# Adding q's rotary products on Pool, with a new order in the scan's tile and in the experts' groups

**Profile.** How to read it: one execution, slowest core, us unless ns; L and a number is a source line. 1 busy time by engine, 2 the same in 40 slices (tenths; PEclk the granted TensorE clock), 3 DMA queues, 4 the chain that set the end, 5 groups by cost and what they waited for, 6 DMA issues and landing times. The chain is left out here.

```text
span 1672.5 us, 32897 instructions
## 1 busy us (share of the span) xinstructions
PE 1503.3 (90%) x10332; PEld 928.0 (55%) x10332; DVE 1229.3 (74%) x2727; ACT 879.1 (53%) x2103; POOL 882.4 (53%) x939
## 2 busy tenths in 40 slices
PE   3489999999979779999999979899999978898985
PEld 1256666666644346666666654365555556675754
DVE  4578888888856468889888865556667685777754
ACT  1467777777742257777777752323333433343433
POOL 3468887888831168878888741124324443333410
PEclk9799999999989899999999989979999999999998
DMA  4010110111010001101110023000000000000001
GB/s 132 6 30 21 23 28 16 28 28 28 20 56 0 20 20 26 27 16 28 28 28 19 23 71 95 0 0 1 0 0 1 0 1 1 1 2 0 0 1 51
DMA packets 35683, 36.60 MB, mean 22 GB/s; under 512 B 6207, under 2 KB 25750, under 8 KB 35606
## 3 DMA queue, kind: packets, MB, share of 16 engines
q1 hardware_dynamic: 35606, 35.64, 8.4%
HBM read 14.66 MB, written 2.10 MB: 10 GB/s over the span
## 5 line engine op out<-in xcount | busy, mean ns | idle before, releaser
L986 ACT ACTIVATE scratch<-bank,big,scratch 128x128 f32<-128x128 f32 x512 | 229.1, 459 | 70.4 <-DVE big L1300 70.4
L711 POOL TENSOR_TENSOR scratch<-scratch,pow_half 128x8 f32<-128x8 f32 x128 | 212.1, 1657 | 10.8 <-POOL scratch L707 0.3
L738 POOL TENSOR_TENSOR big<-big 128x512 f32 (+1 forms) x128 | 163.1, 1274 | 24.2 <-DVE big L1318 13.1
L1775 PE MATMUL bank<-scratch 128*128 128x512 f32 x256 | 133.9, 627 | 26.1 <-DMA scratch<-big 16.9
L1148 ACT ACTIVATE scratch<-bank,scratch 128x512 f32<-128x512 f32 x128 | 82.0, 684 | 139.3 <-PE bank L2145 117.8
L1311 DVE TENSOR_TENSOR_SCAN big<-big,bank 128x512 f32<-128x512 f32 x128 | 152.9, 1195 | 2.3
L2145 PEld LDWEIGHTS bank<-scratch 128*128 128x128 f32 x1024 | 124.3, 194 | 28.2 <-issue 24.4
L1675 DVE SCALAR_TENSOR_TENSOR rot_raw<-bank,scratch,rot_raw 128x128 f32<-128x128 f32 x256 | 71.4, 341 | 91.2 <-PE bank L2145 91.1
L1841 PE MATMUL bank<-big,scratch 128*128 (+1 forms) x256 | 131.9, 597 | 0.0
L1892 PE MATMUL bank<-big,scratch 128*128 (+1 forms) x256 | 131.3, 595 | 0.3 <-DVE big L1318 0.3
L2136 PE MATMUL bank<-scratch 128*128 128x512 f32 x256 | 126.3, 628 | 3.6 <-ACT scratch L1148 2.2
(11 more groups left out here) (253 smaller groups left out, 3337.6 us busy)
## 6 DMA issues: line engine op xcount, KB each, us to landing
scratch<-scratch SPq DMA_DIRECT2D x112, 128.0 KB, 2.3
big<-in_L_attn_x SPq DMA_DIRECT2D x16, 256.0 KB, 4.4
scratch<-in_L_attn_W SPq DMA_DIRECT2D x4, 512.0 KB
scratch<-big SPq DMA_DIRECT2D x16, 128.0 KB, 2.3
out<-scratch SPq DMA_DIRECT2D x4, 512.0 KB, 3.2
scratch<-big SPq DMA_DIRECT2D x16, 127.8 KB, 2.3
scratch<-in_L_ffn_wqkv SPq DMA_DIRECT2D x2, 768.0 KB
scratch<-in_L_attn_h_w SPq DMA_DIRECT2D x4, 256.0 KB
```

The costliest lines, as they stand in the source:

```text
L711: pool.tensor_tensor(rnorm[:, m % 2, h8], sumsq_c[:, h8], pow_half[:, 0:HEADS], ALU.pow).then_inc(rnorm_done.sem, 1)
L738: pool.tensor_tensor(batch(y_all, b), batch(y_all, b), ch[:, s % 2], ALU.add).then_inc(y_added.sem, 1)
L986: ins = act.activation(probs[:, eo, r], bank[4 + eo][:, r * KEYS:(r + 1) * KEYS], ACT.Exp, scale=rnorm[:, m % 2, HEADS + h:HEADS + h + 1], ...
L1775: pe.matmul(bank[w][:, :], hpad[:, WIN + t * P:WIN + (t + 1) * P], wqkv[:, w], start=True, stop=True).then_inc(proj_filled.sem, 1)
```

**Starting point.**

| what | value |
|---|---|
| time, median of 3 runs | 1672.29 us (1669.83 to 1676.05) |
| profiled execution: own time, span | 1674.26 us, 1672.5 us |
| granted TensorE clock, mean | 0.958 of full speed |
| busy over the span: PE, DVE, ACT, Pool | 1503.3, 1229.3, 879.1, 882.4 us |
| 150 to 580 us (first layer's tiles and the start of its feed-forward): PE, DVE, ACT, Pool busy of 430 us | 409.24, 344.21, 267.94, 275.46 us |
| 716 to 1140 us (second layer's tiles, and what stands around them): PE, DVE, ACT, Pool busy of 424 us | 404.97, 326.68, 243.91, 249.49 us |
| 1420 to 1675 us (experts' groups and the end): PE, DVE, ACT, Pool busy of 255 us | 208.94, 165.86, 98.13, 68.33 us |

**Computes.**

```python
x = L0_attn_x                                   # 8 x 512 x 128
xn = layernorm(x)
s = scan(xn)          # h = Abar_t*h + B_t*u_t ; y_t = sum(C_t*h), 16 states
g = silu(local_attention_net(xn))               # 2 layers, 8 heads of 64, window 64
x = x + s * g
...
# one layer of local_attention_net
q, k = l2norm(q) * qs, l2norm(k) * ksc
q = q * cos * scale + rotate_half(q) * sin * scale   # two products and their sum
k = k * cos / scale + rotate_half(k) * sin / scale
attn = softmax(mask(q @ k.T)); x = x + (attn @ v) @ wo; x = x + feed_forward(x)
...
# the experts' half of the second block: 16 heads of 8, then the experts
attn = softmax(scores) @ v ; x1 = x + attn @ out_proj
rp = softmax(layernorm(x1) @ router_w.T); gates = top2(rp)
y = sum over e of gates[e] * (gelu(hn2 @ w1[e]) @ w2[e]) ; x1 + y
```

**Change tried.** In the scan's tile Pool adds q's two products (`sum_q`) and TensorE turns the sum with four transposes. The calls of a tile stand in a new order on TensorE, ACT, DVE and Pool; Pool's additions of the scan's output are done one tile later, between the other steps; squares and their sums are split into k's and q's. In the experts' groups DVE does the attention's sums before the gates; the first group has an order of its own, one step later.

```diff
# Pool
+                def sum_q(it, m):
+                    pool.wait_ge(q_rotary_parts.sem, q_rotary_parts.at(it, m + 1))
+                    pool.tensor_tensor(rot_q[:, 0], rot_q[:, 0], rot_q[:, 1], ALU.add).then_inc(q_rotated.sem, 1)
                     for m in range(MT):
-                        if m + 1 < MT or nxt:
+                        if ahead:
                             rsqrt(it, m + 1, 0)
+                        if behind:
+                            add_y(it, of, 2 * m - 2)
+                        if ahead:
                             rotate_k(it, m + 1)
+                        if behind:
+                            add_y(it, of, 2 * m - 1)
+                        if ahead:
+                            sum_q(it, m + 1)
                             rsqrt(it, m + 1, 1)
-                        add_y(2 * m)
-                        add_y(2 * m + 1)
# ACT, the tile
-                        copy_k(m)
-                        decay(it, b, 2 * m)
+                        if ahead:
+                            square(it, m + 1, 0)
+                        if behind:
+                            copy_probs(it, ring, 1)
                         copy_q(m)
-                        if behind:
-                            copy_probs(it, [ring[0] - 1], 1)
                         if ahead:
-                            square(it, m + 1)
+                            from_turn_bank(it, ring, vals[:, (m + 1) % MT], bank[2][:, :])
                         decay(it, b, 2 * m + 1)
+                        if ahead:
+                            decay(it, b, 2 * m + 2)
                         softmax(m, 0, (0, 1, 2, 3))
                         if ahead:
-                            from_turn_bank(it, ring, vals[:, (m + 1) % MT], bank[2][:, :])
+                            square(it, m + 1, 1)
                         if behind:
                             copy_oT(it, ring, m - 1)
                         softmax(m, 1, (0, 1))
+                        if ahead:
+                            copy_k(it, m + 1)
                         copy_probs(it, ring, 0)
                         softmax(m, 1, (2, 3))
# DVE, the tile
+                        if ahead:
+                            sum_squares(it, m + 1, 0)
                         scan_in(2 * m)
+                        scan(2 * m)
                         if m >= 2 or prev:
                             residual(it, b, m - 2)
-                        if behind:
-                            invert_sums(it, m - 1)
-                        scan(2 * m)
-                        if ahead:
-                            sum_squares(it, m + 1)
-                        maxima(m, 0)
                         if ahead:
                             norm_k(it, m + 1)
                         if behind:
+                            invert_sums(it, m - 1)
+                        maxima(m, 0)
+                        scan_out(2 * m)
+                        if behind:
                             normalise(it, m - 1)
-                        scan_out(2 * m)
                         maxima(m, 1)
                         scan_in(2 * m + 1)
-                        scan(2 * m + 1)
                         if ahead:
                             rotate_q(it, m + 1)
+                            sum_squares(it, m + 1, 1)
+                        scan(2 * m + 1)
                         scan_out(2 * m + 1)
# TensorE, the tile
                     for r in range(PAIRS):
-                        if w:
-                            ins = pe.transpose(bank[1][:, r * P:(r + 1) * P], rot_k[:, 0, r * P:(r + 1) * P], ident[:])
-                        else:
-                            for part in range(2):
-                                ins = pe.matmul(bank[0][:, r * P:(r + 1) * P], rot_q[:, part, r * P:(r + 1) * P], ident[:],
-                                                start=(part == 0), stop=(part == 1), is_transpose=True)
+                        ins = pe.transpose(bank[w][:, r * P:(r + 1) * P], t[:, 0, r * P:(r + 1) * P], ident[:])
...
                             project(it, m + 1, 1)
-                            project(it, m + 1, 0)
+                        turn_qk(it, m, 0)
+                        if behind:
+                            copied[1] = turn_probs(it, ring, m - 1, 1)
+                        scan_b(it, b, 2 * m)
+                        scan_c(2 * m)
+                        if ahead:
+                            values(it, ring, (m + 1) % MT)
                         scores(m)
                         if behind:
                             weigh(it, copied[0], m - 1, 0)
                             weigh(it, copied[1], m - 1, 1)
                         if ahead:
-                            values(it, ring, (m + 1) % MT)
-                        scan_c(2 * m)
+                            project(it, m + 1, 0)
                         scan_b(it, b, 2 * m + 1)
                         if behind:
                             o_turned = turn_o(it, ring, m - 1)
                         scan_c(2 * m + 1)
+                        if ahead:
+                            turn_qk(it, m + 1, 1)
                         copied[0] = turn_probs(it, ring, m, 0)
                         if behind:
                             out_projection(it, o_turned, m - 1)
-                        if ahead:
-                            turn_qk(it, m + 1, 1)
-                            scan_b(it, b, 2 * m + 2)
-                        copied[1] = turn_probs(it, ring, m, 1)
-                        if ahead:
-                            turn_qk(it, m + 1, 0)
# DVE, the experts' groups (step 1; in the first group 4 before, 5 after; the first group's own order is left out here)
-                    if pos and e == step + 1:
-                        sum_qk(m + 1, h, own[0:2])
-                    if pos and e == step + 2:
-                        sum_qk(m + 1, h, own[2:4])
-                        score_max(m + 1, h)
-                    if ahead and e == min(step + 5, EXP - 1):
-                        router_gates(g + 1, 1 - h)
-                        if pos:
-                            score_sum(m + 1, h)
-                    if pos and e == EXP - 1:
-                        sum_pv(m + 1, h, own)
-                        attention_out(m + 1, h)
+                        if pos and e == step - 1:
+                            sum_qk(m + 1, h, own[0:1])
+                        if pos and e == step:
+                            sum_qk(m + 1, h, own[1:2])
+                        if pos and e == step + 1:
+                            sum_qk(m + 1, h, own[2:4])
+                            score_max(m + 1, h)
+                        if pos and e == step + 4:
+                            score_sum(m + 1, h)
+                        if pos and e == step + 5:
+                            sum_pv(m + 1, h, own)
+                        if pos and e == EXP - 1:
+                            attention_out(m + 1, h)
+                        if ahead and e == (EXP - 1 if pos else step + 5):
+                            router_gates(g + 1, 1 - h)
```

More of the change, by code:

```diff
@@ L369, in build @@
         q_rotary_parts = count("q_rotary_parts", TU)
+        q_rotated = count("q_rotated", TU)
         k_rotary_parts = count("k_rotary_parts", TU, True)
@@ L494, in build @@
         e_stored = count("e_stored", 1, True)
-        STEP, FIRST_STEP = 1, 4
+        STEP, FIRST_STEP = 1, 5
         TAIL_E = 6
@@ L730, in _, with add_y @@
                 rotate_k(it0, 0)
+                sum_q(it0, 0)
                 rsqrt(it0, 0, 1)
                 meet(pool, "pool", l * 3 + 3)
+                def add_y(it, b, s):
+                    pool.wait_ge(scan_ch_done.sem, scan_ch_done.at(it, s + 1))
+                    wait_alone(pool, y_added.sem, y_added.at(it, s))
+                    pool.tensor_tensor(batch(y_all, b), batch(y_all, b), ch[:, s % 2], ALU.add).then_inc(y_added.sem, 1)
                 def turn(b, it, prev, nxt):
[L735 to L738, removed]
                     for m in range(MT):
-                        if m + 1 < MT or nxt:
+                        behind = m or prev
+                        ahead = m + 1 < MT or nxt
+                        of = b if m else b - 1
+                        if ahead:
                             rsqrt(it, m + 1, 0)
+                        if behind:
+                            add_y(it, of, 2 * m - 2)
+                        if ahead:
                             rotate_k(it, m + 1)
+                        if behind:
+                            add_y(it, of, 2 * m - 1)
+                        if ahead:
+                            sum_q(it, m + 1)
                             rsqrt(it, m + 1, 1)
-                        add_y(2 * m)
-                        add_y(2 * m + 1)
                 turn(0, it0, False, True)
@@ L752, in _ @@
                 turn(NB - 1, it_last, True, False)
+                add_y(it_last, NB - 1, 2 * MT - 2)
+                add_y(it_last, NB - 1, 2 * MT - 1)
```

(118 more changed lines are left out.)

**Predicted.** TensorE was taken to bound the scan. From 1672 us, 19 us were subtracted for the tiles and 10 us for the experts' groups, giving 1643 us, range 1620 to 1675 us.

**Effect.** Change in run time: -1.1%.

The kernel after the change took 1654.76 us (median of 4 runs, 1653.74 to 1656.69) against 1673.93 us before on the same chip: ratio 0.9886, interval 0.9866 to 0.9906. That is 19 us faster, inside the stated range. The gain did not come from where most of it was expected.

| stretch | before, us | after, us | difference |
|---|---|---|---|
| layer 1: first projection to last output projection | 412.6 | 418.0 | +5.4 |
| layer 2: the same | 412.6 | 418.3 | +5.7 |
| last `w3` product to the last expert's addition | 307.8 | 278.2 | -29.6 |
| all the rest | 539.5 | 537.8 | -1.7 |
| span | 1672.5 | 1652.3 | -20.2 |

What follows compares the result with a forecast made beforehand.

Steps and rivals of the forecast that it cites:

- -19 us for the tiles: Scan tiles: 0.3 of the 0.44 us saved on TensorE per tile comes through, about 19 us over 64 tiles.
- -10 us for the groups: Experts' groups: 10 of the 22 us that TensorE waits for the staged attention are gained.
- TensorE bounds the tile, and four transposes in place of eight matmuls free it: Scan tiles: TensorE, busy 409 of 430 us, sets the pace; halving q's turning saves 0.44 us per tile, 28 us in all.
- the forecast 11.8 us: Scan tile: the time TensorE would need per tile after the change, against 12.25 us between tile starts before.
- Of the 0.44 us per tile 0.3 come through, 19 us over 64 tiles: Scan tiles: some friction expected, so 0.3 of TensorE's 0.44 us saving per tile remains, about 19 us.
- three cycles: Scan tile: TensorE 11.8 us, Pool 11.3 us, k's loop about 11.1 us plus part of an add, within half a microsecond.
- Pool has about 11.3 us of work and fits under TensorE: Scan tile: Pool's work grows from about 10.0 to 11.3 us by one 1.27 us add, under TensorE's 11.8 us.
- Pool's hole of 0.99 us before k's product: Scan tile: Pool idled 0.99 us before the k product; the scan's add would fill that in the new order.
- The case that was named as the way to a slower kernel: Scan tiles: Pool keeps two waits, period 13.2 us, 61 us more, total 1723 us; slower by over 0.5% given 0.12.
- TensorE waited 22 us in the groups for the attention that DVE and Pool prepare; 10 of them were counted as gained: Experts' groups: DVE's sums one expert earlier, gates behind them, start the attention chain sooner; 10 of 22.2 us gained.
- what was expected to move to the next group's first addition: Experts' groups: part of TensorE's 22.2 us wait reappears because the gates stand directly before the next group's first accumulation.

**Why the prediction was right or wrong.**

The main cause of the measured outcome is the order in the experts' groups: with that part alone the kernel took 1646.47 us against 1676.23 us before on the same chip, 29.8 us less. The largest piece of it is the place of the gates: with the gates put back ahead of the attention's sums the whole change took 1673.15 us, 16 us more than with them behind (by the ratios). The tiles' new order took about 10 us back, and not in the run of the tiles, whose distance stayed near 12.3 us, but in a slower start of each layer. TensorE's saving in the tiles came to nothing because a small DVE product, done twice in every tile, began to wait for Pool. The forecast of 1643 us lay near the measured 1654.76 us by luck, since two errors of opposite sign nearly cancel: -19 us for the tiles, measured +11, and -10 us for the groups, measured about -30.

**TensorE bounds the tile, and four transposes in place of eight matmuls free it.** Right: TensorE was busy for 200.00 of 200 us in the tiles before, and from start to start the turning of q fell from 0.87 to 0.44 us a tile, the 0.44 us that were forecast. The change took work off it (194.52 us busy after), and once nothing else held it the tile fell to 11.57 us, lower than the forecast 11.8 us, because some 0.2 us of gaps between matmuls, which the busy time does not show, went with it.

**Of the 0.44 us per tile 0.3 come through, 19 us over 64 tiles.** Wrong; this step failed. The tile went from 12.23 to 12.28 us, and nothing was gained. The step took the durations of the old order into the new one. The product that scales the maxima (128x4, both inputs in SBUF) took 163 ns in the median before and 651 ns after, since the new order puts it beside Pool's instructions on 128x512 elements, whose end it then awaits: 0.48 us, twice in a tile. With one of its inputs moved to PSUM (and the softmax's shift left out) it took 161 ns, the tile 11.57 us and the kernel 1608.94 us. The forecast counted three cycles (TensorE's work, Pool's work, and the way of k from its projection to its copy) and missed a fourth that the change itself made: with its sum on Pool, q goes from Pool over TensorE and the scores to DVE's maxima and, through DVE's order, to the next q's products and back to Pool.

**Pool has about 11.3 us of work and fits under TensorE.** Right: it was 11.0 us (179.80 of 200 us, at 12.28 us a tile), and with the wait of the small product taken away Pool was busy 191 of 200 us and TensorE for 200.00. The forecast filled Pool's hole of 0.99 us before k's product with the scan's addition. That hole was filled (58.6 us over the 64 tiles before, 5.0 us after), but a new one of 0.8 us opened before q's sum (50.9 us over the tiles), behind the small products. The case that was named as the way to a slower kernel, Pool keeping two waits and setting a period of 13.2 us, did not come.

**A cost that was not forecast.** Each layer's tiles start slower. From the first projection to the first scan it took 19.3 us before and 24.4 us after in the first layer, 19.4 us (580.67 to 600.05 us) and 24.8 us (586.50 to 611.27 us) in the second. In the second layer 1.2 us of it pass before TensorE's first product of v, with the first sum of q now ahead of it on Pool, and 4.2 us between that product and the scan, where a projection of k and q's turning now stand. These 5.1 and 5.4 us are nearly all that the layers lost. The kernel with the short product starts as late (24.8 and 24.7 us), so the small product is not the reason. No run tested an order that starts sooner.

**TensorE waited 22 us in the groups for the attention that DVE and Pool prepare; 10 of them were counted as gained.** The mechanism was right and the size off: about 30 us. Three things were missed. The wait fell by 18 us, from 22.2 to 4.3; of what was expected to move to the next group's first addition, 3.2 us stand at one place, and two waits for the next group's normalised input add 2.4 us. Behind the long waits TensorE ran at a lower granted clock (0.56 of full speed in one stretch of 5 us), so that four matmuls took 3.39 us and not 1.88; over the groups the granted clock rose from 0.94 to 0.99. The first group lay outside the stretch that was read: its own new order took away waits of 7.44 and 3.45 us and left 1.46 us and the 3.2 us. Of the 28.6 us that the second to eighth group gained, 11 were there with the gates still first; 7.5 of them are in the second group and fit those waits of the first, which is read from the traces and was not tested alone.

The Trainium skill, on the page "SBUF — State Buffer", section "Who interferes with whom", says that a DVE instruction with two SBUF inputs contends with a GpSimd instruction that reads SBUF, and one with a single SBUF input outside certain modes does not. The trace agrees for Pool's instructions on 128x512 elements: 651 against 161 ns for the same operation with two and with one input there. It does not for Pool's power on 128x8 elements, under which the operation with two inputs in SBUF took 164 ns.

**What to carry to other kernels.**

Work moved to Pool can lengthen DVE's instructions though none of them changed: compare the median duration of each DVE line before and after, and look for ends that coincide with the end of a Pool instruction. A short product on the critical path can be freed by taking one of its inputs from PSUM; the run that showed it left out the softmax's shift, and no run here kept the shift. When a step moves to another engine, write down the new loop that it closes, not only each engine's sum of work, and what the new order costs until that loop runs. Where a stream of matmuls has regular waits, ask which of the results that it waits for is needed first and which only later: here the addition that takes the gates started 4 us after the attention's turning (1519.23 against 1515.11 us), and TensorE had no wait for it at that place.

**What the runs showed of the hardware that was not expected.**

The small product of 128x4 elements behind the maxima (both inputs in SBUF) is done 128 times. After the change 122 of them started while Pool worked on one of two instructions on 128x512 elements and took 0.64 to 0.65 us in the median, ending 0.02 us after Pool's. But Pool's power on 128x8 elements, an instruction of 1.66 us with both inputs in SBUF, did not hold the product up: 62 of the 128 before the change started within it (1.1 us after its start, in the median), ended within it and took 0.16 us, as in these rows of before.

```profile
387.72 1.66 POOL L711 TENSOR_TENSOR scratch<-scratch,pow_half 128x8 f32<-128x8 f32 x1
...
388.83 0.17 DVE L1300 SCALAR_TENSOR_TENSOR big<-big,scratch 128x4 f32<-128x4 f32 x1
```

So what a Pool instruction blocks does not follow from its duration alone. The gates' steps in the groups were held up likewise: the comparison that makes `equal`, 128x256 with both inputs in SBUF, had a shortest time of 418 ns and a median of 1494 ns in the eight groups after the change. The six long ones started under a sum of Pool's on 128x512 or a product on 128x640 elements and ended 0.28 to 0.29 us after it; of the two short ones one ran within a power of Pool's and one beside nothing of Pool's.

```profile
L1617 DVE TENSOR_TENSOR scratch<-scratch x8: 418/1494/1761, 1365.5 to 1604.4; 128x256 f32<-128x256 f32 x8
```
